# Low-rank and router weights multiplied by the output projection on chip, with transposed low rank and gates

### What is the reference?

```python
# third block: grouped-query cross attention, 32 query heads, 8 key heads of 16
x = x + jnp.tanh(g_xattn[1]) * _L1_xattn_ref(_layernorm(x), ctx, wq, wk, wv, wo, ln_w)
#   its last step:  jnp.einsum('bqh,dh->bqd', out, wo)
# fourth block: 8 experts of rank 16, mixed by a router
x = x + jnp.tanh(g_ffn[1]) * _L1_ffn_ref(_layernorm(x), A, B, Wr, br)

def _L1_ffn_ref(x, A, B, Wr, br):
    router_logits = jnp.einsum('bsd,hd->bsh', x, Wr) + br
    scores = H * jax.nn.softmax(router_logits, axis=-1)
    low = jnp.einsum('bsd,hrd->bshr', x, A)
    out = jnp.einsum('bshr,hor,bsh->bso', low, B, scores)
    return SCALING * out
```

### What does the change do?

- The loads gain `won`, the output projection untransposed (1 MB); `wlow` is loaded earlier.
- The mean of `wlow` and its subtraction move ahead of the fp8 stage; `w2 = Wo^T . wlow` (four blocks of 128x136) is made on TensorE in the places of warm-up matmuls and copied by ScalarE.
- Logits and low rank are each a sum of two products, `x2^T` with `wlow` and `o1` with `w2`; the first half of the logits stands ahead of the last value product. The attention's gain goes into the copies `o1`.
- The low rank is made transposed. The exponential is written 16 times per expert, a matmul with the identity transposes it, and VectorE multiplies both. The sum of the exponentials is thereby 16 times as large, hence `EXPERT_GAIN`.
- The transposes of `x3` and of `ls` and their copies are gone.

```diff
-EXPERT_GAIN = EXPERTS * 2.0
+EXPERT_GAIN = EXPERTS * 2.0 * RANK
...
+        won = sb("won", [P, NCH, DM]); w2 = sb("w2", [P, REP, LOW + EXPERTS])
...
-        WQ1_MEAN, WLOW_MEAN, RSB = SC[2], PT[1], PT[0]
-        WO, LG, LOWP, LS = B, SC[0], PT[0], SC[1]
-
-        Y, YQT, Z, XHT, XLT, UP = [A, SC[0]], [SC[1], PT[1]], [A, B], [SC[1], SC[0]], [A, O], [SC[2], PT[1]]
+        WQ1_MEAN, WLOW_MEAN, RSB = SC[2], PT[0], PT[0]
+        WO, LG, LOWT, GATE = B, SC[0], PT[0], SC[1]
+        ALL = LOW + EXPERTS
+        W2P = [O[:, 0:ALL], O[:, ALL:2 * ALL], O[:, 2 * ALL:3 * ALL], PT[1][:, 0:ALL]]
+
+        Y, YQT, Z, XHT, UP = [A, SC[0]], [SC[1], PT[1]], [A, B], [SC[1], SC[0]], [SC[2], PT[1]]
...
             load(wq1[:, :, :], "wq1")
+            load(wlow[:, :, :], "wlow")
+            load(won[:, :, :], "won")
             load(wo1[:, :, :], "wo1")
-            load(wlow[:, :, :], "wlow")
             load(wup[:, :], "wup")
...
                 if n == BANKS + 1:
-                    pe.wait_ge(S["wlow_c"], 1)
+                    pe.wait_ge(S["w2"], 2)
...
                 if n == BANKS:
-                    pe.wait_ge(S["gelu"], 1)
+                    pe.wait_ge(S["w2"], 1)
...
+            def w2_mm(rep):
+
+                if rep == 0:
+                    pe.wait_ge(LD["won"], 16)
+                    pe.wait_ge(S["wlow_c"], 1)
+                for c in range(NCH):
+                    last = mm(W2P[rep], won[:, c, rep * P:(rep + 1) * P], wlow[:, c, :], start=c == 0, stop=c == NCH - 1)
+                if rep >= 2:
+                    last.then_inc(S["w2_mm"], 1)
+
+            def logits_mm(half):
+                for c in range(NCH):
+                    if half == 0:
+                        last = mm(LG[:, 0:EXPERTS], xht[:, c, :], wlow[:, c, LOW:], start=c == 0, stop=False)
+                    else:
+                        last = mm(LG[:, 0:EXPERTS], o1[:, c, :], w2[:, c, LOW:], start=False, stop=c == REP - 1)
+                if half == 1:
+                    last.then_inc(S["lg_mm"], 1)
+
+            def low_mm():
+                for c in range(NCH):
+                    mm(LOWT[:, 0:P], wlow[:, c, 0:LOW], xht[:, c, :], start=c == 0, stop=False)
+                for c in range(REP):
+                    last = mm(LOWT[:, 0:P], w2[:, c, 0:LOW], o1[:, c, :], start=False, stop=c == REP - 1)
+                last.then_inc(S["low_mm"], 1)
...
+            pe.wait_ge(LD["wlow"], 16)
+            for c in range(NCH):
+                last = mm(WLOW_MEAN[:, 0:ALL], share[:, :], wlow[:, c, :], start=c == 0, stop=c == NCH - 1)
+            last.then_inc(S["wlow_mean"], 1)
             for c in range(NCH):
                 pe.wait_ge(S["wq1"], c + 1)
                 last = mm(WQ1_MEAN[:, :], share[:, :], wq1[:, c, :], start=c == 0, stop=c == NCH - 1)
             last.then_inc(S["wq1_mean"], 1)
 
 
-            warm(8, O)
+            w2_mm(0)
             pe.wait_ge(S["identb"], 1)
             for c in range(NCH):
                 pe.wait_ge(S["yu"], c // 2 + 1)
@@ -365,13 +398,8 @@
                 last.then_inc(S["z_mm"], 1)
 
 
-            pe.wait_ge(LD["wlow"], 16)
-            for c in range(NCH):
-                last = mm(WLOW_MEAN[:, 0:LOW + EXPERTS], share[:, :], wlow[:, c, :], start=c == 0, stop=c == NCH - 1)
-            last.then_inc(S["wlow_mean"], 1)
-
-
-            warm(9, O)
+            for rep in range(1, REP):
+                w2_mm(rep)
...
+            pe.wait_ge(S["probs"], 2 * BANKS)
+            logits_mm(0)
             values(2 * BANKS - 1)
             wo_mm(2)
             wo_mm(REP - 1)
 
 
-            pe.wait_ge(S["probs"], 2 * BANKS)
-            warm(4, UP[0])
-            pe.wait_ge(S["x3"], 1)
-            for c in range(NCH):
-                last = pe.transpose(XLT[c // 2][:, c % 2 * P:(c % 2 + 1) * P], x3[:, c * P:(c + 1) * P], ident)
-                if c % 2 == 1:
-                    last.then_inc(S["xlt_mm"], 1)
-            pe.wait_ge(S["wlow_c"], 1)
-            for c in range(NCH):
-                pe.wait_ge(S["xlt"], c // 2 + 1)
-                last = mm(LG[:, 0:EXPERTS], xlt[:, c, :], wlow[:, c, LOW:], start=c == 0, stop=c == NCH - 1)
-            last.then_inc(S["lg_mm"], 1)
-            for c in range(NCH):
-                last = mm(LOWP[:, 0:LOW], xlt[:, c, :], wlow[:, c, 0:LOW], start=c == 0, stop=c == NCH - 1)
-            last.then_inc(S["low_mm"], 1)
-            warm(3, UP[0])
+            logits_mm(1)
+            low_mm()
+            warm(2, UP[0])
+            pe.wait_ge(S["el"], 1)
+            mm(GATE[:, 0:P], el[:, :], ident, start=True, stop=True)\
+                .then_inc(S["gate_mm"], 1)
             pe.wait_ge(S["ls"], 1)
-            pe.transpose(LS[:, 0:P], ls[:, :], ident).then_inc(S["ls_mm"], 1)
-            pe.wait_ge(S["lst"], 1)
             pe.wait_ge(LD["wup"], 16)
             for h in range(2):
-                mm(UP[h][:, 0:HALF], lst[:, :], wup[:, h * HALF:(h + 1) * HALF], start=True, stop=True)\
+                mm(UP[h][:, 0:HALF], ls[:, :], wup[:, h * HALF:(h + 1) * HALF], start=True, stop=True)\
...
-                act.activation(o1[:, rep, :], O1[rep % 2][:, 0:P], ACT.Copy).then_inc(S["o1"], 1)
+                act.activation(o1[:, rep, :], O1[rep % 2][:, 0:P], ACT.Copy, scale=gain[:, 1:2]).then_inc(S["o1"], 1)
...
+            act.wait_ge(S["w2_mm"], 1)
+            act.activation(w2[:, 0:3, :], O[:, 0:3 * ALL].rearrange("p (r e) -> p r e", r=3), ACT.Copy)\
+                .then_inc(S["w2"], 1)
+            act.wait_ge(S["w2_mm"], 2)
+            act.activation(w2[:, 3, :], PT[1][:, 0:ALL], ACT.Copy).then_inc(S["w2"], 1)
             for n in range(BANKS, 2 * BANKS):
                 probs(n)
                 if n == 2 * BANKS - 3:
                     o1_copy(0)
             for rep in range(1, REP):
                 o1_copy(rep)
-            for h in range(2):
-                act.wait_ge(S["xlt_mm"], h + 1)
-                act.activation(xlt[:, 2 * h:2 * h + 2, :], XLT[h][:, 0:HALF].rearrange("p (c i) -> p c i", c=2),
-                               ACT.Copy).then_inc(S["xlt"], 1)
+            act.wait_ge(S["low_mm"], 1)
+            act.activation(lowt[:, :], LOWT[:, 0:P], ACT.Copy).then_inc(S["lowt"], 1)
             act.wait_ge(S["nml"], 1)
-            act.activation(el[:, :], lg[:, :], ACT.Exp, bias=nml[:, 0:1], accum_out=sl[:, 0:1]).then_inc(S["el"], 1)
-            act.wait_ge(S["ls_mm"], 1)
-            act.activation(lst[:, :], LS[:, 0:P], ACT.Copy).then_inc(S["lst"], 1)
+            act.activation(el[:, :].rearrange("p (e r) -> p e r", e=EXPERTS),
+                           lg[:, :].unsqueeze(2).to_broadcast([P, EXPERTS, RANK]), ACT.Exp, bias=nml[:, 0:1],
+                           accum_out=sl[:, 0:1]).then_inc(S["el"], 1)
...
             dve.tensor_scalar(ya[:, :], yd[:, :], rs[:, 1:2], 1.0 / FP8_SHIFT, ALU.mult, ALU.mult).then_inc(S["ya"], 1)
+            dve.wait_ge(S["wlow_mean"], 1)
+            dve.tensor_tensor(wlow[:, :, :], wlow[:, :, :],
+                              WLOW_MEAN[:, 0:LOW + EXPERTS].unsqueeze(1).to_broadcast([P, NCH, LOW + EXPERTS]),
+                              ALU.subtract).then_inc(S["wlow_c"], 1)
...
-            dve.wait_ge(S["wlow_mean"], 1)
-            dve.tensor_tensor(wlow[:, :, :], wlow[:, :, :],
-                              WLOW_MEAN[:, 0:LOW + EXPERTS].unsqueeze(1).to_broadcast([P, NCH, LOW + EXPERTS]),
-                              ALU.subtract).then_inc(S["wlow_c"], 1)
...
-            dve.scalar_tensor_tensor(out=x3[:, :], in0=WO[:, :], scalar=gain[:, 1:2], in1=x2[:, :], op0=ALU.mult,
-                                     op1=ALU.add).then_inc(S["x3"], 1)
+            dve.tensor_tensor(x3[:, :], WO[:, :], x2[:, :], ALU.add).then_inc(S["x3"], 1)
...
             dve.wait_ge(S["el"], 1)
-            dve.wait_ge(S["low_mm"], 1)
-            dve.tensor_tensor(ls[:, :].rearrange("p (e r) -> p e r", e=EXPERTS),
-                              LOWP[:, 0:LOW].rearrange("p (e r) -> p e r", e=EXPERTS),
-                              el[:, :].unsqueeze(2).to_broadcast([P, EXPERTS, RANK]), ALU.mult).then_inc(S["ls"], 1)
             dve.reciprocal(rl[:, :], sl[:, :]).then_inc(S["rl"], 1)
+            dve.wait_ge(S["gate_mm"], 1)
+            dve.wait_ge(S["lowt"], 1)
+            dve.tensor_tensor(ls[:, :], GATE[:, 0:P], lowt[:, :], ALU.mult).then_inc(S["ls"], 1)
...
+        "won": chunks(wo1.T),
```

More of the change, by code:

```diff
@@ L112, in flamingo_block @@
         o1 = sb("o1", [P, REP, P]); x3 = sb("x3", [P, DM])
-        xlt = sb("xlt", [P, NCH, P])
-        lg = sb("lg", [P, EXPERTS]); nml = sb("nml", [P, 1]); el = sb("el", [P, EXPERTS]); sl = sb("sl", [P, 1])
-        rl = sb("rl", [P, 1]); gup = sb("gup", [P, 1]); ls = sb("ls", [P, LOW]); lst = sb("lst", [P, P])
+        lg = sb("lg", [P, EXPERTS]); nml = sb("nml", [P, 1]); el = sb("el", [P, LOW]); sl = sb("sl", [P, 1])
+        rl = sb("rl", [P, 1]); gup = sb("gup", [P, 1]); ls = sb("ls", [P, P]); lowt = sb("lowt", [P, P])
```

(11 more changed lines are left out.)

### What did one profiled run look like?

One profiled execution on the slowest core, in us unless ns is written; L12 is line 12 of the kernel. 1 busy time (PEld: TensorE's weight loads), 2 busy tenths in 40 slices (PEclk: granted clock), 3 DMA queues, 4 the chain that ended last, 5 costly groups with the idle time before them and its releaser, 6 DMA issues.

```text
span 79.6 us, 1298 instructions; the slowest of 8 cores (77.9 to 79.6 us)
## 1 busy us (share of the span) xinstructions
PE 67.6 (85%) x406; PEld 38.0 (48%) x406; DVE 55.6 (70%) x133; ACT 41.7 (52%) x172; POOL 29.6 (37%) x38
## 2 busy tenths in 40 slices
PE   5999993199997399899949879999999999898850
PEld 2336542134553176664318258577645464337530
DVE  4478712998999989999494995465977678344540
ACT  0700106999947397499807431099798871103300
POOL 6120000589859568991200002005585543002000
PEclk9999999965999999999999999999999999999999
DMA  1978989999710000000000000000000000000003
GB/s 23 264 94 309 252 177 287 346 378 333 274 66 10 0 0 4 0 0 0 0 0 8 0 0 0 0 0 0 0 0 0 4 0 8 0 0 0 0 0 132
DMA packets 2168, 5.91 MB, mean 74 GB/s; under 512 B 369, under 2 KB 881, under 8 KB 1778
## 3 DMA queue, kind: packets, MB, share of 16 engines
q1 hardware_dynamic: 1872, 4.77, 20.9%
q10 hardware_dynamic: 290, 1.07, 4.4%
HBM read 5.57 MB, written 0.26 MB: 73 GB/s over the span
## 4 chain that ended last, share of the span: by engine, by line
PE 40%; DVE 23%; DMA 14%; ACT 10%; issue 5%; POOL 3%; ACTq 1%; DVEq 1%
DMA wf<-in_wf 14%; PE SC L209 9%; PE PT L222 7%; PE B L292 5%; PE O L257 3%; DVE nmax L598 3%; ACT wq L486 3%; POOL prob L805 3%; ACT k1b L490 3%; DVE wm L546 3%; DVE wm L549 2%; DVE probt L609 2%; PE B L276 2%; PE SC L184 2%; PE A L257 1%
## 5 line engine op out<-in xcount | busy, mean ns | idle before, releaser
L436 ACT ACTIVATE prob<-SC,nmax 128x128 f32<-128x128 f32 x64 | 22.5, 373 | 6.8 <-DVE nmax L598 6.8
L805 POOL TENSOR_TENSOR prob<-prob,prec 128x512 f32<-128x512 f32 x14 | 14.8, 1059 | 12.3 <-DVE prec L603 12.3
L436 ACT ACTIVATION_READ_ACCUMULATOR prob<-SC,nmax 128x1 f32 x64 | 13.6, 213 | 0.0
L598 DVE TENSOR_REDUCE nmax<-SC 128x4 f32<-128x512 f32 x16 | 11.0, 686 | 3.5 <-PE SC L209 3.1
L202 PE MATMUL SC<-k,q 128*128 128x512 f32 x16 | 9.6, 696 | 3.2 <-ACT prob L436 3.2
L222 PEld LDWEIGHTS PT<-w,prob 128*128 128x128 f32 x56 | 6.9, 147 | 7.6 <-issue 3.9
L609 DVE COPY probt<-PT 128x512 f32<-128x512 f32 x14 | 9.4, 675 | 1.1 <-PE PT L222 1.1
L800 POOL TENSOR_TENSOR rs<-ve,halfm 128x1 f32<-128x1 f32 x4 | 2.4, 604 | 19.8 <-DVE ve L538 19.8
L222 PE MATMUL PT<-w,prob 128*128 128x128 f32 x56 | 9.1, 288 | 0.3
L209 PE MATMUL SC<-k1b,q 128*128 128x512 f32 x16 | 8.3, 612 | 0.0
L819 POOL TENSOR_TENSOR wt<-ws,wm 128x512 f32<-128x512 f32 x4 | 4.9, 1214 | 9.3 <-DVE wm L549 9.3
(11 more groups left out here) (159 smaller groups left out, 109.5 us busy)
## 6 DMA issues: line engine op xcount, KB each, us to landing
wf<-in_wf ACTq DMA_DIRECT2D x1, 1024.0 KB, 10.8
wq<-in_wq SPq DMA_DIRECT2D x1, 1024.0 KB, 15.0
wo<-in_wo SPq DMA_DIRECT2D x1, 1024.0 KB, 17.1
wkv<-in_wkv SPq DMA_DIRECT2D x1, 512.0 KB, 13.5
wlow<-in_wlow SPq DMA_DIRECT2D x1, 272.0 KB, 17.2
x<-in_x SPq DMA_DIRECT2D x1, 256.0 KB, 2.6
ctxn<-in_ctxn SPq DMA_DIRECT2D x1, 256.0 KB, 9.8
maskb<-in_mask SPq DMA_DIRECT2D x1, 256.0 KB, 11.5
```

Of the source, the lines that this page charges most:

```text
L436: last = act.activation(prob[:, n % P_BUFS, h, :], SC[n % S_BANKS][:, h * P:(h + 1) * P], ACT.Exp, bias=nmax[:, n, h:h + 1], accum_out=psu ...
L598: dve.tensor_reduce(nmax[:, n, :], SC[n % S_BANKS][:, :].rearrange("p (h j) -> p h j", h=BH), AX_X, ALU.max, negate=True).then_inc(S["nmax ...
L805: pool.tensor_tensor(at, at, prec[:, n, :].unsqueeze(2).to_broadcast([P, BH, P]), ALU.mult)\
```

### How long did it take before?

| | before |
|---|---|
| time, median of 3 runs | 81.17 us (80.91 to 82.88) |
| time of the profiled execution | 81.43 us |
| its span (slowest core, core 4) | 79.6 us |
| busy TensorE / VectorE / ScalarE / GpSimd | 67.6 / 55.6 / 41.7 / 29.6 us |
| granted TensorE clock, mean of core 4 | 0.979 |

### What did the forecast say?

The prediction took the kernel around the change to be bound by a serial chain, not an engine's throughput. Its terms summed as 81.17 + 0.95 (middle) + 0.25 (tail) = 82.4 us; it said 82.3 us, range 81.3 to 83.2.

### What happened to the run time?

New time over old: 1.0175, so slower.

The changed kernel takes 83.03 us (median of 4 executions, 82.3 to 83.77) beside 82.03 us before, median of the 4 executions measured with them (80.91 to 83.55). The ratio is 1.0175, with a 95% interval of 1.0102 to 1.0248: slower, by about 1.4 us on 81.17. The interval doesn't say whether by more than 2%. Ratios here leave out executions in which one die was disturbed or that took over 1.5% longer than the kernel's fastest, so a ratio needn't equal the quotient of the two medians beside it. The two medians are 1.00 us apart, less than the ratio says.

A forecast was written before the change was run, and what follows sets the result against it.

The forecast's parts named there:

- The middle term: Middle stage: moved mean pass shifts the chain by about 0.95 us; centring, weight product and its copies cost nothing.
- The tail term: Tail: projection's end slips about 0.7 us, removed work repays about 0.45, so the up projection comes 0.25 us later.
- The rival for a time that isn't slower: Behind the projection: cheap back-to-back eight-column matmuls shrink the chain by a microsecond, giving 81.1 us; no separate chance given.
- within 2%: Whole kernel: the changed time lies within 2% of before; chance 0.70.
- slower by over 2%: Whole kernel: needs one more exposed wait, such as the weight product delaying the second residual's transposes; chance 0.24.

### Why was the prediction right or wrong?

**What made the kernel slower.** The column mean of the low-rank and router weights was put on TensorE ahead of the column mean of the query weights. That mean feeds a copy on ScalarE, behind which stands the absolute value that VectorE waits for in the fp8 stage. From the GELU to the VectorE step behind the absolute value took 6.67 us before and 7.60 us after, on every core: 0.93 of the 0.96 us by which the whole path from the GELU to the up projection grew. With this move alone in the kernel before it was again 7.60 us, all else on the path as before, and that kernel was slower than before by a ratio of 1.0273 (1.0195 to 1.0352). With the two passes swapped back in the changed kernel, the stretch was 6.92 us.

**The middle term** said about 0.95 us for the moved pass, with the subtraction hidden in VectorE's gap and the weight product free where warm-ups had stood. Right on the chain: 0.93 us. The product's four blocks delayed nothing: the second residual's transposes waited for VectorE before and after (after 0.65 and 0.76 us of idling; on the one core whose clock had fallen the transposes still began 0.54 us behind the start of VectorE's step, as on the others).

**The tail term failed.** The prediction said the logits ahead of the last value product would cost 0.7 us and the removed transposes and copies repay only 0.45, so 0.25 us of loss. The first part was right, 0.65 us; with these matmuls behind the projection instead, 0.55 us of it went, and where the last 0.10 comes from was not traced. The second was too small: 0.62 us came back. The step that failed is the length of the work behind the projection. The prediction let the second half of the logits and sixteen low-rank matmuls last up to 3.3 us, the sum of three groups of the old timeline (1.03 and twice 1.14). They took 2.69 us (0.79, 0.99 and 0.91), because such groups overlap in a timeline: the low-rank group starts at 73.06 while the logits of 0.95 us from 72.25 run to 73.20. The exponential started 2.98 us behind the projection's end instead of 3.44, and from its start to the up projection it took 1.41 us instead of 1.58, as the transpose with its copy went and a gate matmul came. With only the tail of the change in the kernel the ratio was 1.001 (0.9955 to 1.0065) and the path within 0.03 us of before. The term should have been zero.

**What the prediction didn't have.** Warm-up matmuls were counted as free to remove since real passes of like length took their place. On the chain that held. But the gaps of TensorE in the middle moved and grew: 1.58 us of idling instead of 0.65 where only the mean pass had moved, and there the granted clock fell to the lower level (0.50) on two of eight cores, which took 30.2 and 30.0 us to the last value product where the others took 28.77. In the changed kernel one core had such a fall, from about 41.5 us, and was 0.74 us longer; it was not the slowest core. The Trainium skill, "TensorE: Matmul & The Clock Gate", section "What's actually happening", says that the throttled level is the default and activity releases it, and that the moment of the transition varies; the trace agrees, with two cores of eight falling after equal idling.

**What stays open** is why the ratio 1.0175, about 1.4 us, has more than the path's 0.96. Two explanations stand. One is the clock: with the idle time filled by warm-ups no core fell behind the first attention in the profile, and the mean span exceeded that of before by 0.3 to 0.4 us less than without the fill. The ratios did not follow (1.0273 and 1.0175 without the fill, 1.0254 and 1.0191 with it), and the changed kernel with the passes swapped back had a mean span 0.73 us above before on a path 0.27 us longer, without any such fall in its profile. The other is scatter: the medians of all executions, 83.03 and 82.03 us, are 1.00 us apart, which the path alone explains, while executions of the kernel before differ by 2.6 us among themselves (80.91 to 83.55). Neither is shown.

**The rival for a time that isn't slower** was that eight-column matmuls cost so little that the chain behind the projection shrinks by a microsecond. It shrank by 0.62 us, and mostly not for that reason: eight of them took 0.99 us ahead of the value product and 0.79 us behind the projection, about 0.1 us each, beside 0.99 us for eight of 128 columns. What the trace shows beside them is the load of 128x128 weights, 0.97 us of weight loads for eight. The Trainium skill, "TensorE: Matmul & The Clock Gate", section "Wait — 56ns, not 53.3ns?", gives about 25 ns as the least distance between the starts of two matmuls however few columns they have; by that alone eight would take 0.2 us, an estimate from the page's figure. The trace lies far above this floor, 0.99 us, where each brings weights of its own.

**The number.** Forecast were 82.3 us, 1.4% above 81.17, and 0.70 for a change within 2%. The direction was told, and the ratio 1.0175 is near the forecast 1.4%, but partly by luck: the path alone gives 81.17 + 0.96 = 82.1 us, and the tail's error of +0.25 happened to stand where the ratio has 0.4 us more than the path. With an interval from 1.0102 to 1.0248, "within 2%" and "slower by over 2%" both stay possible.

### What carries over to other kernels?

Before work is moved into a "free" place, ask which engine's next result stands behind it in program order: here 1.09 us of weight preparation, for a product first used over 30 us later, went ahead of a mean that the critical path needed at once. Cutting transposes and copies from a serial tail pays only down to the next path beside it; here that was the root of the variance together with the low-rank matmuls themselves: the maximum behind the one and the copy behind the other ended within 0.05 us (75.36 and 75.41). Where cores reach the changed place up to 2 us apart, cut the path at a common instruction and compare stretches: they repeat within 0.02 us where no clock falls, while the program's time scatters by over 1 us. Durations of neighbouring groups in a timeline overlap, so don't add them up: 3.3 us by such a sum were 2.69 us on the path.

### What did the runs show of the hardware that wasn't expected?

- At equal idle time of TensorE (1.57 or 1.58 us on all eight cores, with the mean pass alone moved) the granted clock fell on two cores and stayed on six. Matmul groups at the lower level took 1.91 us instead of 1.06 (eight of 128x128).
- A matmul with 8 columns costs nearly what one with 128 costs when each loads its own float32 weights: 0.99 us for eight, against 0.99 us (0.79 us right behind the projection).
- The stretches from the GELU to the up projection repeat to 0.02 us over eight cores, except where the clock falls. The scatter of the program's time comes mostly from ahead of them, where the GELU starts up to 3.9 us apart (30.43 to 34.31 with the first half of the logits behind the projection), and partly from behind: the end with the output store took 3.86 to 4.29 us.
